# A graph network kernel on one core: pieces of its dense work, its transposes and its last value tile are put elsewhere

### What is the reference?

```python
def layernorm(x): return (x - mean(x)) / sqrt(var(x) + 1e-5)

def sage(x, src, dst, Wl, bl, Wr):                 # two of these, relu after each
    summed = segment_sum(x[src], dst)
    return summed / max(count(dst), 1)[:, None] @ Wl.T + bl + x @ Wr.T

def gin(h, src, dst, W1, b1, W2, b2):              # the last graph layer
    x = h + segment_sum(h[src], dst)
    return relu(x @ W1 + b1) @ W2 + b2

def routed_attention(x, ...):                      # the last layer
    logits = relu(x.mean(axis=0) @ r_w1 + r_b1) @ r_w2 + r_b2
    i = argmax(softmax(logits))                    # picks 8, 4 or 1 key/value heads
    return attention(x @ wq[i], x @ wk[i], x @ wv[i], heads=8) @ wo[i]

x = x + relu_sage(relu_sage(layernorm(x)))
x = x + expert_layer(layernorm(x))                 # product keys, top 16, gelu, 8 heads
x = x + gin(layernorm(x))
x = x + routed_attention(layernorm(x))
```

### What does the change do?

Four things change. (1) `AHEAD = 1`: one dense piece stands ahead of the first group of counts, and piece n + 1 behind group n, where it was piece n - 2; tiles 2 and 3 of x get a transfer of their own, issued earlier, as does `wB`. (2) In the last graph layer the products with the unit matrix go; GpSimd adds the unit matrix to the diagonal blocks of the counts, after the last aggregation of the second layer and in the last steps of the pipeline. (3) The transposes of the normalized tiles leave the loop of `gin_inner` and `gin_outer`: the tiles are kept in `vals`, three are transposed ahead of the last `gin_outer` and the others behind it, in two banks in turn; VectorE adds the tiles up, and TensorE takes the column sums of that sum and of the last tile, straight from the rows. (4) The values of the last tile are computed between the scores of the first tile's heads 1 and 2. The diff, without declarations:

```diff
ZERO_ACT, ZERO_DVE = 6, 3
-DENSE_AT = 2
+AHEAD = 1
 REM_WINDOW = 8
...
 HALF = TOP_ROWS * TOPK
+LAST_VALUES = {(1, 1): (0, 1), (1, 2): (2,), (2, 2): (3,)}
 CELLS = HALF + TOP_ROWS
...
 MASK_SCALE = -(2.0 ** -125)
-HALF_EXACT = 2048
+HALF_EXACT = 2047
 SUM_BANKS = (3, 4, 1, 5, 0, 6, 7, 5, 0, 6)
...
             return adj_hl[:, k // 2, 1, k % 2, :]
+        adj_16 = adj[:, :, :].rearrange("p s n -> p (s n)").bitcast(FP16)
+        own_step = 4 * ADJ_W + 2 * ROWS
+        def own_columns(a):
+            views = []
+            for i in range(2):
+                at = (2 * a + i) * ADJ_W + ROWS * i
+                views.append(adj_16[0:ROWS, at:at + 4 * own_step].rearrange("p (m n) -> p m n", n=own_step)[:, :, 0:ROWS])
+            for i in range(2):
+                at = (2 * a + i) * ADJ_W + ROWS * i + 4 * own_step
+                views.append(adj_16[0:ROWS, at:at + ROWS].unsqueeze(1))
+            return views
+        own_h, own_l = own_columns(0), own_columns(1)
+        unit_h = xres[:, 0:ROWS].bitcast(FP16).rearrange("p (a n) -> p a n", a=2)
         xA = regA[:, :, :].rearrange("p t n -> p (t n)").bitcast(FP16).rearrange("p (t a n) -> p t a n", a=2, n=D)
...
         psE = ps[:, 2, :]
+        psMean = ps[:, 0, 0:FC]
+        psX4 = [cols(1), cols(7)]
         psf = ps[0:ROWS, :, :].rearrange("p a b -> p (a b)")
...
             sp.dma_start(wA[:, :, :], w_view(a["Wl0T"])).then_inc(sage0_in, 16)
+            sp.dma_start(regA[0:ROWS, 2:4, :], x_tiles[:, 2:4, :]).then_inc(x_second, 16)
+            sp.dma_start(wB[:, :, :], w_view(a["Wr0T"])).then_inc(sage0_own_in, 16)
             sp.wait_ge(bias_cut_set, 4)
...
                     sp.dma_start(biases[32 * r:32 * r + 1, i, :], bias_cut[:, r, i, :]).then_inc(bias_set, 16)
-            sp.dma_start(wB[:, :, :], w_view(a["Wr0T"])).then_inc(sage0_own_in, 16)
-            sp.dma_start(regA[0:ROWS, 2:TILES, :], x_tiles[:, 2:TILES, :]).then_inc(x_in, 16)
+            sp.dma_start(regA[0:ROWS, 4:TILES, :], x_tiles[:, 4:TILES, :]).then_inc(x_in, 16)
             for freed in FREED:
...
+            def unit_parts():
+                g.wait_ge(x1_norm, TILES + FREE)
+                g.wait_ge(own_ready, 1)
+                nc.gpsimd.tensor_tensor(unit_h[0:ROWS, 1, :], ident_h[0:ROWS, 0:ROWS],
+                                        maxdeg[0:ROWS, 1:2].broadcast_to([ROWS, ROWS]), ALU.mult).then_inc(own_set, 1)
+                g.wait_ge(own_set, 1)
+                nc.gpsimd.tensor_tensor(unit_h[0:ROWS, 0, :], ident_h[0:ROWS, 0:ROWS], unit_h[0:ROWS, 1, :], ALU.subtract
+                                        ).then_inc(own_set, 1)
+            def own_counts(views, i):
+                if i == 0:
+                    unit_parts()
+                g.wait_ge(own_set, 2)
+                g.wait_ge(s1_agg, TILES)
+                for v_ in views:
+                    last = nc.gpsimd.tensor_tensor(v_, v_, unit_h[0:ROWS, i:i + 1, :].broadcast_to([ROWS, v_.shape[1], ROWS]),
+                                                   ALU.add)
+                last.then_inc(own_set, 1)
...
                     gelu_end(t - 2)
+                    if isinstance(t, int) and t == TILES:
+                        own_counts(own_h, 0)
+                    elif isinstance(t, int) and t == TILES + 1:
+                        own_counts(own_l, 1)
                     shift(t - 2)
...
                 elif t == 2:
+                    act.wait_ge(x_second, 16)
+                elif t == 4:
                     act.wait_ge(x_in, 16)
...
                 act.wait_ge(x4_tr, t + 1 + FREE)
-                nc.scalar.copy(x4T[:, :, ds(t * ROWS, ROWS)], psTr).then_inc(x4_trT, 1)
+                nc.scalar.copy(x4T[:, :, ds(t * ROWS, ROWS)], psX4[t % 2]).then_inc(x4_trT, 1)
...
                 gin_relu(t)
-                if t >= 2:
-                    x4_T(t - 2)
-            x4_T(TILES - 2)
+            for t in range(TILES - 1):
+                x4_T(t)
+            act.wait_ge(x4_cols, 1)
+            nc.scalar.mul(meanc[:, :], psMean, 1.0 / NODES).then_inc(r_mean, 1)
             x4_T(TILES - 1)
...
                 nc.scalar.mul(cross[64:128, c, at], o[64:128, :], DHEAD ** -0.5).then_inc(q_high, 1)
-            for t in range(TILES):
+            for t in range(TILES - 1):
                 act.wait_ge(k_v, t + 1)
...
                 kinds = turns(t, h)
+                if first(t) and h == 4:
+                    act.wait_ge(k_v, TILES)
+                    nc.scalar.copy(vals[:, TILES - 1, :], ps[0:ROWS, 7, :]).then_inc(v_set, 1)
                 if not first(t) and h == 0:
...
                     onehots(n + 2)
-                piece = n - 1 - DENSE_AT
-                if piece >= 0 and piece % 4 == 1:
+                piece = n - 1 + AHEAD
+                if piece % 4 == 1 and piece // 4 < TILES - 2:
                     neighbour_low(piece // 4)
-            in_loop = (GROUPS - DENSE_AT - 2) // 4 + (1 if (GROUPS - DENSE_AT - 2) % 4 >= 1 else 0)
-            for t in range(in_loop, TILES - 2):
-                neighbour_low(t)
...
             v.wait_ge(degrees_set, 1)
-            nc.vector.tensor_reduce(maxdeg[0:1, 0:1], adj[0:1, TILES, 0:NODES], X, ALU.max).then_inc(degrees_set, 1)
+            nc.vector.tensor_reduce(maxdeg[0:ROWS, 0:1], adj[0:ROWS, TILES, 0:NODES], X, ALU.max).then_inc(degrees_set, 1)
             v.wait_ge(degrees_set, 2)
+            nc.vector.tensor_scalar(maxdeg[0:ROWS, 1:2], maxdeg[0:ROWS, 0:1], float(HALF_EXACT), None, ALU.is_gt
+                                    ).then_inc(own_ready, 1)
             nc.vector.tensor_scalar(flagi[0:1, 1:2], maxdeg[0:1, 0:1], float(HALF_EXACT), None, ALU.is_gt
...
                 v.wait_ge(x4_rstd, 2 * t + 2)
-                v.wait_ge(x4_tr, t + FREE)
-                nc.vector.tensor_scalar(row[0:ROWS, :].unsqueeze(1), xs[0:ROWS, ds(t, 1), :], mv[0:ROWS, 0, 0:1], rstd[0:ROWS, 0:1],
+                nc.vector.tensor_scalar(vals[:, ds(t, 1), :], xs[0:ROWS, ds(t, 1), :], mv[0:ROWS, 0, 0:1], rstd[0:ROWS, 0:1],
                                         ALU.subtract, ALU.mult).then_inc(x4_norm, 1)
-            def tile_sums(t):
-                v.wait_ge(x4_trT, t + 1 + FREE)
-                nc.vector.tensor_reduce(tile_sum[:, ds(t, 1), :].rearrange("p t c -> p (t c)"),
-                                        x4T[:, :, ds(t * ROWS, ROWS)], X, ALU.add).then_inc(x4_sum, 1)
+            def row_sums(t):
+                v.wait_ge(x4_norm, t + 1)
+                v.wait_ge(x4_sum, t)
+                v.nop(nofuse=True)
+                nc.vector.tensor_tensor(row[0:ROWS, :].unsqueeze(1), row[0:ROWS, :].unsqueeze(1), vals[:, ds(t, 1), :],
+                                        ALU.add).then_inc(x4_sum, 1)
             x3_tile(0)
+            v.wait_ge(x4_norm, 1)
+            nc.vector.tensor_copy(row[0:ROWS, :], vals[:, 0, :]).then_inc(x4_sum, 1)
             with v.Fori(1, TILES - 1) as t:
-                tile_sums(t - 1)
                 x3_tile(t)
+                row_sums(t)
             x3_tile(TILES - 1)
-            tile_sums(TILES - 2)
-            tile_sums(TILES - 1)
-            v.wait_ge(x4_sum, TILES)
-            nc.vector.tensor_reduce(meanc[:, :], tile_sum[:, :, :].rearrange("p t c -> p c t"), X, ALU.add
-                                    ).then_inc(r_mean, 1)
-            v.wait_ge(r_mean, 1)
-            nc.vector.tensor_scalar(meanc[:, :], meanc[:, :], 1.0 / NODES, None, ALU.mult).then_inc(r_mean, 1)
             v.wait_ge(r_logit, 1)
...
+            for i in range(AHEAD):
+                dense_piece(i)
             for n in range(GROUPS):
...
                 count(n % 2).then_inc(adj_counted, 1)
-                if n >= DENSE_AT:
-                    dense_piece(n - DENSE_AT)
-            in_loop = GROUPS - DENSE_AT
+                dense_piece(n + AHEAD)
+            in_loop = GROUPS + AHEAD
             dense_piece(in_loop)
...
-            def sum_term(t, f, k, i, counts, stop=False):
+            def sum_term(t, f, k, i, counts, start=False, stop=False):
                 return mm(psSum[t][:, f, :], xA[0:ROWS, k, i, 128 * f:128 * f + 128],
-                          counts(k)[0:ROWS, t * ROWS:(t + 1) * ROWS], start=False, stop=stop)
+                          counts(k)[0:ROWS, t * ROWS:(t + 1) * ROWS], start=start, stop=stop)
...
                 for f in fs:
-                    if 0 in ks:
-                        for i in range(2):
-                            mm(psSum[t][:, f, :], xA[0:ROWS, t, i, 128 * f:128 * f + 128], ident_h[0:ROWS, 0:ROWS],
-                               start=f == i == 0, stop=False)
                     for k in ks:
                         for i in range(2):
-                            sum_term(t, f, k, i, adj_h)
+                            sum_term(t, f, k, i, adj_h, start=f == k == i == 0)
...
                     pe.wait_ge(ln3_done, TILES + FREE)
+                    pe.wait_ge(own_set, 4)
                     for t in tiles:
...
                 if drained == 1:
```

(47 more changed lines are left out.)

### Where does the old version spend its time?

How to read it: one execution, slowest core, us unless ns; L and a number is a source line. 1 busy time by engine, 2 the same in 40 slices (tenths; PEclk the granted TensorE clock), 3 DMA queues, 4 the chain that set the end, 5 groups by cost and what they waited for, 6 DMA issues and landing times.

```text
span 1062.5 us, 21685 instructions
## 1 busy us (share of the span) xinstructions
PE 983.2 (93%) x7404; PEld 706.4 (66%) x7404; DVE 667.8 (63%) x1956; ACT 451.7 (43%) x1033; POOL 203.7 (19%) x347
## 2 busy tenths in 40 slices
PE   2999998989999999888999599998999999999997
PEld 2555566656677667678787355547787777877775
DVE  8799553399999999970222444307666666656553
ACT  4444511134555555552212233316555544654552
POOL 2111000144666666662000000000000000000000
PEclk9999999999999999998999899999999999999999
DMA  5600100000000000400000053100000000000000
GB/s 142 160 1 2 39 22 1 11 11 12 11 10 10 10 10 10 152 4 2 1 2 1 2 150 79 35 0 1 11 0 10 10 10 3 6 10 10 10 0 20
DMA packets 23399, 26.29 MB, mean 25 GB/s; under 512 B 7746, under 2 KB 14146, under 8 KB 23340
## 3 DMA queue, kind: packets, MB, share of 16 engines
q1 hardware_dynamic: 23340, 25.48, 8.7%
HBM read 19.06 MB, written 2.56 MB: 20 GB/s over the span
## 4 chain that ended last, share of the span: by engine, by line
PE 60%; DVE 24%; issue 6%; ACT 4%; DMA 3%; POOL 1%; DVEq 1%; SPq 1%; ACTq 0%; POOLq 0%
PE ps L1718 11%; PE ps L2011 7%; PE ps L1928 6%; PE ps L1996 6%; DVE i L1336 5%; PE ps L1725 4%; PE ps L1738 4%; PE ps L1971 4%; DVE work L1366 4%; DVE v L1334 4%; PE ps L1623 3%; PE ps L1972 3%; DVE z L1364 3%; PE ps L1612 3%; DVE nmax L1505 3%
## 5 line engine op out<-in xcount | busy, mean ns | idle before, releaser
L1045 ACT ACTIVATE adj<-ps,nmax 125x226 f32<-125x226 f32 (+3 forms) x160 | 123.5, 777 | 143.1 <-DVE nmax L1505 74.0
L1505 DVE TENSOR_REDUCE nmax<-ps 125x1 f32<-125x1250 f32 x80 | 115.7, 1446 | 35.2 <-PE ps L1972 34.3
L1996 PEld LDWEIGHTS ps<-ident,adj 125*125 125x125 f32 x800 | 118.3, 187 | 17.3 <-DVE wC L1521 0.5
L1996 PE MATMUL ps<-ident,adj 125*125 125x125 f32 x800 | 128.1, 274 | 0.7 <-DVE wC L1521 0.3
L1718 PE MATMUL ps<-wD,colB 128*125 128x512 f32 x200 | 91.2, 598 | 6.1 <-ACT regB L1060 4.4
L769 POOL COPY adj<-rinv 125x512 f32<-125x512 f32 x10 | 6.1, 613 | 443.3 <-DVE rinv L1543 443.3
L1971 PE MATMUL ps<-adj,regA 128*125 128x512 f16 (+2 forms) x240 | 85.9, 358 | 3.0 <-ACT adj L1045 2.9
L1972 PE MATMUL ps<-adj,regA 128*125 128x512 f16 (+2 forms) x240 | 81.1, 338 | 0.0
L1718 PEld LDWEIGHTS ps<-wD,colB 128*125 128x125 f32 x200 | 36.1, 187 | 49.3 <-issue 43.2
L1336 DVE FIND_INDEX8 i<-v,work 125x8 uint32<-125x256 f32 x160 | 64.0, 420 | 0.0
L1334 DVE MAX8 v<-work 125x8 f32<-125x256 f32 x160 | 55.3, 412 | 10.6 <-ACT work L887 10.6
(11 more groups left out here) (256 smaller groups left out, 2089.5 us busy)
## 6 DMA issues: line engine op xcount, KB each, us to landing
xres<-in_x SPq DMA_DIRECT2D x10, 250.0 KB
out_x<-adj SPq DMA_DIRECT2D x10, 250.0 KB
regA<-in_x SPq DMA_DIRECT2D x1, 2000.0 KB
adj<-adj SPq DMA_DIRECT2D x8, 208.5 KB, 4.1
wA<-in_Wl0T SPq DMA_DIRECT2D x1, 1024.0 KB, 12.7
wB<-in_Wr0T SPq DMA_DIRECT2D x1, 1024.0 KB, 5.5
wC<-in_Wl1T SPq DMA_DIRECT2D x1, 1024.0 KB, 22.4
wD<-in_Wr1T SPq DMA_DIRECT2D x1, 1024.0 KB, 18.7
```

Of the source, the lines that this page charges most:

```text
L1045: nc.scalar.activation(probs[h % 2][:, lo:hi], psScore(h % 2)[:, lo:hi], ACT.Exp, bias=nmax[0:ROWS, h:h + 1], accum_out=psum_p[0:ROWS, i, ...
L1505: nc.vector.tensor_reduce(nmax[0:ROWS, h:h + 1], psScore(h % 2), X, ALU.max, negate=True).then_inc(a_max, 1)
L1996: last = tr(psTP[bank][:, ROWS * (k - lo):ROWS * (k - lo + 1)], probs[h % 2][:, ROWS * k:ROWS * (k + 1)], idr)
```

### How fast was the old version?

| | before |
|---|---|
| time, median of 3 runs | 1065.87 us (1064.33 to 1066.55) |
| the profiled execution | 1064.7 us, span 1062.5 us |
| mean granted clock of TensorE | 0.987 |
| TensorE (PE) busy | 983.2 us, 93% |
| VectorE (DVE) busy | 667.8 us, 63% |
| ScalarE (ACT) busy | 451.7 us, 43% |
| GpSimd (POOL) busy | 203.7 us, 19% |
| chain that ended last | PE 60%, DVE 24%, issue 6%, ACT 4%, DMA 3% |

### What was expected?

TensorE, busy 93% of the span, was taken as the bound, with its waits and work counting where it or its feeding chain limits. 7.3 + 3.2 + 0.5 + 2.2 = 13.2 us off 1065.9 gave 1052.7 us, range 1048 to 1058.

### Did it help?

Faster: a run takes 1.7% less time than it did.

The changed kernel takes 1047.7 us (median of 4 runs, 1046.3 to 1048.46) against 1065.1 us of the kernel before, timed beside it: ratio 0.9834, 95% interval 0.9816 to 0.9851, or 17.7 us less (15.9 to 19.6).

What follows compares the result with a forecast made beforehand.

Steps and rivals of the forecast that it cites:

- The front: All ahead of the first aggregation: the wait for x goes and three dense pieces fewer stand behind the counts; 7.3 us less.
- the term for the end of that loop: Loop of counts: ends only 1 to 2 us earlier, because VectorE's one-hots and additions fill its period.
- What comes behind the loop: Between the loop of counts and the first aggregation: three dense pieces fewer are left, about 2 us each.
- What limits the stretch now: Behind the loop of counts: ScalarE's casts of the counts become nearly as late as the dense work; no separate size.
- The last graph layer and the router: Transposes and three tiles' identity products leave the loop of tiles, column sums give some back; net 3.2 us less.
- the last dense product about 5 us earlier: Last graph layer's loop of tiles: without eight transposes of 0.65 us and three tiles' identity products, about 5 us gained.
- the column sums: Before the router: each as large as the router's product, 1.83 us, so they give back 2 to 3 us.
- The unit matrix: Last graph layer: identity products, two in 0.27 us and eight per tile, leave three tiles where TensorE is the limit.
- GpSimd's additions fit into its idle time: Last aggregation and pipeline's last steps: GpSimd's additions to the counts fit its idle time there; no separate size.
- The 0.5 us for the earlier tiles: Seven tiles done earlier in the last graph layer: TensorE waits for others, so removed identity products count only 0.5 us.
- The values: Attention: the last tile's values, 3.4 us, move to where TensorE idles; idle time slightly too short, so 2.2 us remain.
- The way to the other side: GpSimd's additions hold the expert layer's last two tiles, the low-clock first piece delays all counts; end at 1069, slower 0.03.

### Why the prediction had the direction right and the gain too small

**Main cause.** About half of the gain is the front, that is, all that stands ahead of the first aggregation. With the new transfers of x and the new order of the dense pieces, and nothing else changed, the kernel took 1056.47 us against 1066.35, 9.1 us less of the 17.7. The loop of counts no longer stops for x and three pieces fewer stand behind it, so the first aggregation starts at 122.36 us instead of 131.79. It takes both: the transfers alone gave 4.6 us (2.3 to 6.8), the order alone 1.4 us more (from 0.4 less to 3.1 more). With the order alone, TensorE stood 9.13 us waiting for the third tile, whose transposes now come three groups earlier while x still lands at about 41 us.

**The front, forecast 7.3 us, measured 9.1 (9.43 in the trace).** The mechanism was right: no stop for x, three pieces fewer behind the loop of counts. The step that failed here is the term for the end of that loop, which was too small: "1 to 2 us" where it ends 3.34 us earlier (111.91 to 108.57). It had named only the wait of 1.94 us ahead of the third tile's transposes, in one trace; in three other traces with the same front that wait was 3.14, 3.41 and 3.41 us and the loop ended at 113.25 to 114.10, against which the change gains 4.7 to 5.5 us. VectorE's 33 additions behind the first took 90.93 us before and 84.86 after: 6.07 us of stops went, among them 3.72 us behind the first dense piece, which ran in 3.75 us while counts waited behind it; 2.73 us were paid for the piece ahead (first addition at 23.71 instead of 20.98). In the changed kernel the slow first piece runs at 18.47, ahead of all counts, and delays only the first addition.

What comes behind the loop came out as forecast, 6.1 us less (19.88 to 13.79), but partly by luck: 1.79 of it is eight products that took 5.39 us before, at a granted clock of 0.68, where such eight take 3.60 at full clock. With the transfers alone, where they took 3.70, the stretch was 18.19 us. What limits the stretch now was forecast rightly. The end of the chain in the kernel before, and in the changed kernel from the last counts on (start, us, what; cuts marked):

```profile
117.06 3.44 PE ps L1623 x8
...
120.71 2.27 PE ps L1651 x20
122.98 5.32 PE ps L1612 x8
128.30 3.43 PE ps L1623 x8
...
131.95 0.22 PE ps L1738
```

```profile
110.97 1.47 DVE maxdeg L1273
...
113.57 2.38 ACT xs L893 x2
...
115.97 1.23 ACT adj L897
...
119.47 1.14 ACT adj L898
120.61 0.48 ACT regB L888
121.09 0.50 ACT regA L884
...
121.61 0.70 DVE regA L1193
```

Before, every step from 110.94 on is TensorE's; after, ScalarE's casts of the counts and VectorE's last subtraction are what the aggregation waits for, and TensorE idles 1.25 us ahead of it. By this chain one more dense piece moved forward would gain nothing; it wasn't tried.

**The last graph layer and the router, forecast 3.2 + 0.5 us; the two parts alone measured 4.7 + 1.7.** The forecast had the last dense product about 5 us earlier, and it was: with the transposes and three tiles' unit products out of the loop, first to last dense product takes 76.71 us instead of 81.94, 5.2 less, of which 3.9 are the transposes' part and 1.3 the unit matrix's, each measured alone. The lengths of the rows that the forecast named wouldn't give that: eight transposes at 0.65 us and twelve pairs of unit products at 0.27 are 8.4 us. Rows overlap; from its start to the start of the next row a set of transposes takes 0.48 us and a pair 0.11. Nor is 5 us less the 2 to 3 of the column sums the 3.2 us that the forecast went on with.

The step that failed is the column sums. The forecast took each as 1.83 us, like the router's product, and let them give 2 to 3 us back. They gave nothing back: the stretch from the last dense product to the router's became 0.49 us shorter, in the kernel with the transposes alone as in the whole change. Two things were wrong. First, the forecast put at nothing the time for which TensorE stood still in that stretch, 4.91 us of 9.88 before, in two waits: 1.88 us ahead of the router's product, while VectorE finished the column mean, and 3.03 us ahead of the last transposes, for VectorE's normalization of the last tile:

```profile
600.80 0.65 PE L1586 MATMUL ps<-ident,row 125*128 125x125 f32 x4 [3.03 <-DVE row L1415]
```

In the changed kernel, and with the transposes alone, TensorE was busy there for 8.78 us of 9.39 instead of 4.97 of 9.88: the column sums and the transposes that came out of the loop fill what had been idle. Second, the sums took 0.95 us each, not 1.83. The 1.83 us came from a stretch in which TensorE ran at half its clock: granted clock 0.50 from 603.33 to 606.20, the 1.2 GHz level, after it had been idle for 3.03 and 1.88 us with little between. In the changed kernel TensorE was busy 5.44 of the 6.05 us ahead of the router's product and kept 1.00, the 2.4 GHz level; the product took 1.01 us. The windows of the two traces around it (us, then busy time of PE, PEld, DVE, ACT and POOL, granted clock, DMA share, GB/s), before and after:

```profile
603.33:606.20 2.87, 2.42 (x10) 2.25 (x10) 0.06 (x1) 0.26 (x1) 0.00 (x0) 0.50 0.02 6
```

```profile
583.00:589.05 6.05, 5.44 (x47) 4.76 (x45) 2.11 (x4) 3.45 (x7) 0.77 (x2) 1.00 0.00 0
589.05:591.00 1.95, 1.39 (x12) 1.22 (x10) 0.16 (x1) 0.84 (x2) 0.00 (x0) 1.00 0.00 0
```

The Trainium skill, page "TensorE: Matmul & The Clock Gate", section "What's actually happening", says that this is a gate and no boost: "the default state is throttled, and activity releases the throttle." These two traces agree, with 0.50 behind the idle stretch before and 1.00 in the busy one after. A third shows that it isn't as simple: with the transposes alone, TensorE was busy 5.47 of the 6.08 us ahead of the router's product, in the same order of work at 1.00, and yet the product took 1.74 us at 0.52. So the change doesn't secure the faster router, and what decides it isn't shown.

**The unit matrix.** Right that it counts only where TensorE is the limit: first to last dense product became 1.3 us shorter with it alone. Right too that GpSimd's additions fit into its idle time. The 0.5 us for the earlier tiles isn't borne out, nor refuted: from the last tile's transposes in the pipeline to the first dense product of the last graph layer it took 77.18 us with the unit matrix alone and 77.13 in the changed kernel, and 75.33 to 77.89 in six traces without it. Part of that scatter is TensorE's clock. In both kernels with the unit matrix the products that follow a wait of 2.7 to 2.9 us ran at the low clock, 32 of them in 5.96 and 6.01 us; without it they took 3.84 in three kernels, 4.50 in the kernel before, 4.61 and 5.12 in two others. The length of the wait doesn't tell these apart: it was 2.75 us ahead of one of the 3.84 and 2.44 ahead of the 4.50. Whether having fewer products there makes the drop likelier, or the runs drew it, wasn't tried.

**The values, forecast 2.2 us, measured 2.4 with that part alone.** The mechanism and the size were right: the first score came 3.4 us sooner and 1.06 us was given back among the scores of the first tile. In the changed kernel the way from the first product of the keys to the first score became only 2.64 us shorter: the granted clock was 0.50 in its first 5.2 us and 0.92 in the next 6.0, where it was 0.56 and 1.00 before.

**The way to the other side** was that GpSimd's additions hold the last two tiles by several us and the first slow piece delays all counts. The first half didn't happen; the second did, 2.73 us, and was less than the stops it replaced. That the low clock makes the first piece slow is likely but not shown: it took 3.40 us where a later one takes 1.96, and with the order alone such a piece took 3.75 us at a granted clock of 0.50, but the profile gives 1.00 for the first piece's own stretch (18.40 to 21.70).

### What carries over to other kernels?

When work is moved ahead in a loop that two engines fill, look at what it waits for at its new place: here the new order gained nothing by itself, and moved the aggregation another 6.35 us forward (128.56 to 122.21) once the data came early. Before pricing work that is put somewhere, look how long the engine stands still there: here 3.8 us of work more fitted into a stretch that became 0.49 us shorter. Take a small product's duration only from a stretch at the clock that it will meet: the router's product took 1.83 us at 0.50 and 1.01 at 1.00. Count what a loop loses from its first to its last step, not from the one wait that stands out. And where a term is a microsecond or two, read it in more than one trace: the same front ended its loop of counts anywhere from 111.91 to 114.10 us.

### What was not expected of the hardware?

TensorE's low clock came and went between kernels at the same place: behind the 20 small products of the degrees, eight dense products took 5.39 us in the kernel before, 5.16 with the transposes alone and 5.38 with the unit matrix alone and with the values alone (granted clock 0.67 to 0.70), but 3.70 with the transfers alone (1.00); the order of work in that stretch is the same in all of them.

GpSimd's price was plain: a sum of 125 x 500 numbers of 16 bits took up to 1.07 us, one of 125 x 125 0.40, the four operations on a half of the counts 2.81. The Trainium skill's "GPSIMD Engine Reference", section "3.1 Elementwise — side-by-side cycle accounting", gives about 2.6 cycles per element at 1.2 GHz for a tensor_tensor; the estimate by that page is 500 x 2.6 / 1.2 = 1083 ns, and the trace agrees with 1067. For 125 elements the same estimate is 271 ns, and there the trace doesn't agree: it has 399.
